# Four folded value convolutions instead of two in the first stage of a four-layer kernel

## The edit

Every second batch is folded (1, 3, 5 and 7) instead of every fourth (3 and 7). The counts of the waits follow from that.

```diff
-    folded = lambda b: b % 4 == 3
+    folded = lambda b: b % 2 == 1
     GROUPS = (range(0, 2), range(2, B))
-    convs_before = lambda b: 3 * b - b // 4
+    convs_before = lambda b: 3 * b - b // 2
...
-            return (s_fv, (b + 1) // 4) if i == 2 and folded(b) else (s_conv, convs_before(b) + i + 1)
+            return (s_fv, (b + 1) // 2) if i == 2 and folded(b) else (s_conv, convs_before(b) + i + 1)
...
-                            act.wait_ge(s_fv, (b + 1) // 4)
+                            act.wait_ge(s_fv, (b + 1) // 2)
```

## The program it belongs to

```python
def _dwconv_silu(x, w):          # w: 128 channels x 4 taps
    xp = jnp.pad(x, ((0, 0), (Kc - 1, 0), (0, 0))).transpose(0, 2, 1)
    y = jax.lax.conv_general_dilated(xp, w[:, None, :], (1,), 'VALID', feature_group_count=w.shape[0], ...)
    return jax.nn.silu(y.transpose(0, 2, 1))
...
q = _dwconv_silu(hidden @ Wq.T, conv_q)
k = _dwconv_silu(hidden @ Wk.T, conv_k)
v = _dwconv_silu(hidden @ Wv.T, conv_v)
beta = jax.nn.sigmoid(hidden @ Wb.T)
gate = hidden @ Wg.T
...
x = x + _L0_attn_ref(_layernorm(x), ...)
x = x + _L0_ffn_ref(_layernorm(x), ...)
x = x + _L1_attn_ref(_layernorm(x), ...)
x = x + _L1_ffn_ref(_layernorm(x), ...)
```

## The kernel as it stood

| what | value |
|---|---|
| time, median of 3 runs | 868.09 us (862.68 to 869.03) |
| profiled execution, its own time | 868.17 us |
| span of its profile | 866.4 us |
| PE busy over the span | 645.9 us (75%) |
| DVE busy over the span | 607.4 us (70%) |
| ACT busy over the span | 359.7 us (42%) |
| first stage, from the span's start to the first instruction of the second | 80.4 us |

### One profiled run, no edit

How to read it: one execution, slowest core, us unless ns; L and a number is a source line. 1 busy time by engine, 2 the same in 40 slices (tenths; PEclk the granted TensorE clock), 3 DMA queues, 4 the chain that set the end, 5 groups by cost and what they waited for, 6 DMA issues and landing times. The chain is left out here.

```text
span 866.4 us, 10746 instructions
## 1 busy us (share of the span) xinstructions
PE 645.9 (75%) x3141; PEld 429.4 (50%) x3141; DVE 607.4 (70%) x1536; ACT 359.7 (42%) x758; POOL 443.2 (51%) x426
## 2 busy tenths in 40 slices
PE   3891933573674565487899979999967989999676
PEld 2340421432442433257846679999644544444355
DVE  5995788599999999996565444433395665767467
ACT  1784511123322322321732355555333155656374
POOL 1402458786897888664006703333231567666204
PEclk9996865786976885778789989999996999999979
DMA  4366900000000000400081140000300000000002
GB/s 113 72 146 136 162 20 0 0 0 0 1 0 25 1 24 0 134 25 9 18 268 45 53 126 26 26 26 26 106 11 9 1 0 1 2 1 1 1 13 85
DMA packets 52056, 37.15 MB, mean 43 GB/s; under 512 B 10656, under 2 KB 43584, under 8 KB 52000
## 3 DMA queue, kind: packets, MB, share of 16 engines
q1 hardware_dynamic: 49760, 31.87, 15.7%
q0 software_dynamic: 2240, 4.61, 1.6%
HBM read 16.11 MB, written 11.44 MB: 32 GB/s over the span
## 5 line engine op out<-in xcount | busy, mean ns | idle before, releaser
L938 ACT ACTIVATE B_P<-B_S,B_Gam 128x64 f32<-128x64 f32 x127 | 52.3, 412 | 189.9 <-DVE B_S L1193 182.8
L656 PE MATMUL bank<-B_work,ident 128*128 128x512 f32 x112 | 66.3, 758 | 72.5 <-POOL B_work L552 72.5
L552 POOL TENSOR_TENSOR B_work<-B_S,q 128x1024 f32<-128x1024 f32 (+2 forms) x36 | 81.6, 2302 | 43.0 <-issue 35.7
L1956 POOL TENSOR_TENSOR U_p<-U_p,U_sum 128x512 f32<-128x512 f32 x64 | 65.1, 1042 | 32.3 <-DVE U_sum L2026 32.3
L656 PEld LDWEIGHTS bank<-B_work,ident 128*128 128x128 f32 x112 | 27.0, 249 | 107.4 <-POOL B_work L552 73.9
L1470 POOL DMA_INDIRECT expert_y<-X_xd,M_token x38 | 36.3, 955 | 85.0 <-ACT X_xd L1597 85.0
L1748 DVE TENSOR_TENSOR X_eT<-X_sg,bank 128x512 f32<-128x512 f32 x38 | 26.1, 688 | 60.4 <-PE bank L1538 56.1
L1193 DVE TENSOR_REDUCE B_S<-B_P 128x64 f32<-128x320 f32 x127 | 61.2, 482 | 4.2 <-DVE B_P L1181 0.4
L2021 DVE TENSOR_REDUCE U_nmax<-bank 128x1 f32<-128x512 f32 x64 | 40.9, 682 | 30.4 <-PE bank L1902 30.2
L1174 DVE TENSOR_REDUCE B_X<-xT_buf 128x32 f32<-128x288 f32 x128 | 57.8, 452 | 4.7
L634 PE MATMUL bank<-xn_buf,ident 128*128 128x256 f32 x128 | 36.0, 444 | 30.4 <-POOL xn_buf L767 30.2
(11 more groups left out here) (321 smaller groups left out, 1675.4 us busy)
## 6 DMA issues: line engine op xcount, KB each, us to landing
X_xd<-sorted_x SPq DMA_DIRECT2D x10, 258.0 KB, 5.4
sorted_x<-B_zero SPq DMA_DIRECT2D x1, 2560.0 KB, 17.0
A_x<-in_L_attn_hidden SPq DMA_DIRECT2D x8, 256.0 KB, 5.1
q<-A_proj SPq DMA_DIRECT2D x8, 256.0 KB, 3.3
x<-A_proj SPq DMA_DIRECT2D x8, 256.0 KB, 4.0
v<-A_proj SPq DMA_DIRECT2D x8, 256.0 KB, 4.6
expert_y<-B_zero SPq DMA_DIRECT2D x1, 2048.0 KB, 18.8
B_work<-v SPq DMA_DIRECT2D x32, 64.0 KB, 2.0
```

The costliest lines, as they stand in the source:

```text
L552: return eng.tensor_tensor(out[:, :, i, :, :], S[:, st + n0:st + n1, :, :].rearrange("p n v k -> p k n v"), bc(q4[:, :, m * NB + n0:m * NB ...
L656: nc.tensor.matmul(bank(O_BANK), g.ident[:, :], by_k[k], start=(k == 0), stop=False)
L938: nc.scalar.activation(P2[:, n % 2, :, :, C].rearrange("p v k -> p (v k)"), S[:, n % SR, :, :].rearrange("p v k -> p (v k)"), ACT.Copy, sc ...
L1956: nc.gpsimd.tensor_tensor(row, row, ssum[:, n:n + 1].to_broadcast([P, T]), ALU.mult).then_inc(s_nr, 1)
```

## Timing with the edit

| | before | after |
|---|---|---|
| median of 22 runs | 866.25 us | 870.57 us |
| profiled execution, its own time | 868.17 us | 869.47 us |
| its span | 866.4 us | 867.5 us |
| VectorE's first tap instruction, in it | 27.70 us | 26.69 us |
| TensorE's first record of batch 2, in it | 33.91 us | 35.19 us |

A forecast was written before the change was run, and what follows sets the result against it. With every second batch folded, TensorE was taken to set the first stage's pace: 4.9 us more less about 0.8 us of stalls, about 4 us on 868.1, gives 872 us; predicted 871.5 us, range 865 to 876 us.

The forecast's parts named there:

- TensorE's added passes: First stage, folded batches: eight passes for v take 3.60 us where two would take under 1 us.
- The balance of a pair of batches: First stage: an unfolded plus a folded batch cost TensorE 12.3 us, VectorE 9.9 us, so TensorE sets the pace.
- wait for the banks: First stage: with every second batch folded, VectorE waits for TensorE's banks; no size given for the wait.
- The sum: First stage: two more folded batches add 4.9 us to TensorE's end, less about 0.8 us of stalls: 4.1 us later.
- short stalls of TensorE behind ScalarE: First stage: TensorE's present short stalls behind ScalarE give back about 0.8 us.
- The tail: End of first stage: it hangs on TensorE's gate of batch 7, so the whole tail shifts by about 4 us.
- The strongest way to the other side: First stage: VectorE remains the limit, TensorE running ahead in six banks; 3.9 us come off, 864 us; no separate chance given.

## Review

### Why the prediction was right

**The outcome.** A rise to 871.5 us from 868.1 was predicted, with TensorE's added passes as its cause; measured were 870.57 us against 866.25, a ratio of 1.0041 (1.0026 to 1.0057). So both the way and the size of the change were met. The absolute number has a little luck in it: the 868.1 us were the median of three runs and 1.9 us above the later median, and the prediction's sum gave 872, which it lowered to 871.5 without a reason.

**The main cause is TensorE's work, and it is shown.** A folded batch takes TensorE three matmuls more. When only these were added (v made four times over in batches 1 and 5, with VectorE's and ScalarE's work left as it was), the kernel took 870.42 us, 1.0036 of the kernel before (1.0013 to 1.0058), about what the change itself cost. When only VectorE and ScalarE were relieved (two more folded batches, with a single tap of v made by TensorE in them), it took 866.30 us, 0.9992 of before (0.9968 to 1.0017). So the time that the change took from VectorE, 6 x 0.657 = 3.9 us, was worth nothing that can be measured, and the passes that it gave TensorE cost the whole difference.

**The balance of a pair of batches.** The prediction set TensorE's 12.3 us for an unfolded and a folded batch against VectorE's 9.9 us, and concluded that TensorE would set the pace. In the changed kernel both engines go round in 12.46 us a pair, and VectorE is busy for 9.93 of it and waits 2.53. The prediction had it wait for the banks; the wait runs through ScalarE, which stands 2.47 us for the columns that TensorE transposes behind the folded v and reaches the next first taps only after its gate, the SiLU of the batch before and a copy. That VectorE ran without a gap for 43.4 us before did not make it the limit of the stage: with the same TensorE work and less of its own it only waited. The Trainium skill's page FP8 and Floating Point Precision (section TensorE Precision Notes) says that a true float32 matmul makes four passes; by the 215.7 ns that its page TensorE: Matmul & The Clock Gate gives for 512 columns back to back at the full clock (section Wait — 56ns, not 53.3ns?), one would take 0.86 us, as an estimate. The trace agrees in the time: the three matmuls of batch 2 before begin at 33.91 us and the next work at 36.48, 0.86 us each, though the records show two passes and not four.

**The sum.** Predicted were 4.9 us for two folded batches, less 0.8 us of short stalls of TensorE behind ScalarE that fall away. From batch 2 on the sum held: batch 5 took 7.39 instead of 5.38 us (that is 2.44 less the 0.43 of its stalls), batch 6 lost another 0.33 us of stalls, batch 2 took 0.12 more, the tail behind batch 7's start 0.10 less, and the second stage began 1.69 us later, counted from batch 2:

```profile
51.33 2.74 PE L318 MATMUL bank<-A_xnT,A_wT 128*128 128x512 f32 x6
...
56.71 2.74 PE L318 MATMUL bank<-A_xnT,A_wT 128*128 128x512 f32 x6
```

These are batches 5 and 6 before; in the changed kernel they start at 52.72 and 60.11 us. Batch 1 was oversized for the profiled pair: it took 8.05 instead of 6.66 us, only 1.39 more, because TensorE was granted less of the low clock in it than in the execution before (0.89 against 0.50 in the stretch from 28 to 30 us). With its own start 0.11 us earlier, that gives 2.97 us at the second stage. Two executions that had the full clock in batch 1 took 7.53 and 7.38 us for it with as many passes, and the sum had used 7.39. With the full clock in both kernels the whole shift would be 2.44 + 1.69 = 4.1 us, as an estimate, and that is what was predicted.

**The tail.** It was predicted that the end hangs on TensorE's gate of batch 7 and moves with it. From ScalarE's gate to the second stage it is 12.14 us before and 12.03 after. With the gate put ahead of the last folded convolution of v, and all work kept, it is 12.05 us again, the gate comes 2.98 us earlier than in the changed kernel, counted from batch 2, and the kernel took 865.68 us, 0.9976 of before (0.9953 to 0.9999); against the kernel before its second stage begins 0.44 us earlier, so a part of that lies behind the stage. So what the change costs at the end is not TensorE's whole length but where in it the gate stands.

**The strongest way to the other side** was that VectorE remains the limit and 864 us come out. It fell with the run in which VectorE and ScalarE were relieved and TensorE was not given more, at 866.30 us. How little VectorE counted was not foreseen: with no batch folded and 47.32 us of taps the kernel took 867.23 us, 0.9990 of before (0.9966 to 1.0014). The stage then ends on VectorE, but its tail from the last tap is 6.09 us instead of 9.37, so 3.9 us more work cost 0.66 us of the stage.

### What to carry to other kernels

An engine that runs without a gap is not the limit of a stage if another engine's gap-free work and the chain behind it end later; compare what each would take for one round of the loop before work is moved between them, and here 12.3 us against 9.9 us was decisive. At the end of a stage look for the instruction after which the distance to the next stage stays the same over variants (12.0 to 12.1 us behind the gate in five of the six kernels here; 15.15 with no batch folded, where VectorE ended last), and ask what stands ahead of it in its engine's order. Ten moves issued one behind the other were half of that distance.

### What the runs showed that was not expected

**The moves' issue.** The ten moves of batches 6 and 7 follow each other at 0.64 us on the one queue, 6.3 us from 69.46 to 75.78 before, and the second stage begins 5.26 us after the last of them is issued (75.19 to 80.45). In the run with the gate ahead this queue, and not VectorE's taps, was what ended last. The Trainium skill's page DMA: Bandwidth & Descriptors (section Issuing engines are not separate DMA queues) says that starting moves from several engines saves only the sequencer's time to initiate them, usually small beside the move itself. For a single move the trace agrees: 0.64 us from one issue to the next stand against medians of 3.3 to 4.6 us from issue to landing for the five kinds of move before. Ten in a row on one queue add up all the same, to 6.3 of the some 12 us behind the gate. Whether another engine's issuing would save them is not shown; no run here tried it.

**The clock ahead of batch 2.** Behind TensorE's wait for ScalarE's copy of batch 1's columns the granted clock fell from 2.4 to 1.2 GHz in some executions and not in others. By stretches of 2 us from 24 to 32 us, with the length of the stretch, PE's busy time, its instructions and the granted clock (1.00 is 2.4 GHz and 0.50 is 1.2 GHz), it was before (some stretches left out):

```profile
...
26.00:28.00 2.00, 1.71 (x4) 0.85 0.00 0
28.00:30.00 2.00, 2.00 (x4) 0.50 0.00 0
...
```

and in the changed kernel:

```profile
24.00:26.00 2.00, 0.72 (x1) 0.76 0.00 0
26.00:28.00 2.00, 2.00 (x4) 0.50 0.00 0
28.00:30.00 2.00, 2.00 (x6) 0.89 0.00 0
...
```

while in the run with the passes alone it stayed at full speed:

```profile
...
26.00:28.00 2.00, 1.61 (x4) 1.00 0.00 0
28.00:30.00 2.00, 2.00 (x6) 1.00 0.00 0
...
```

The wait ahead of it was 3.36, 2.33, 3.30 and 2.31 us in the four executions in which the clock fell (before, changed, one tap in two batches, none folded) and 2.41 and 3.13 us in the two in which it did not (passes alone, gate ahead), so its length does not tell the cases apart. Between the changed kernel and the run with the passes alone it made 1.4 us of the stage, a good part of what this study measures. Each kernel was profiled once, so whether a kernel tends to one case stays open.
